# Taking the matmuls on constants out ahead of the transposes of the first four heads

## What was changed

The two lines that issue these matmuls go: two ahead of the transposes of head 0, two for head 1, one for head 2, one for head 3. The waits around them stay. The other calls of `keep_warm` in the kernel stay too.

```diff
                 else:
                     pe.wait_ge(S["pT_done"], h - 1)
-                if h < 4:
-                    keep_warm(2 if h < 2 else 1, ident, cst0[:, 0:TOK], PT_BANK[h % 2])
                 pe.wait_ge(S["p_done"], TT * (h + 1))
```

## The program it belongs to

```python
attn = jnp.einsum('bqc,bkc->bqk', qf * scale, kf)
attn = attn.reshape(B * nh, H, W, H, W) + rel_h[:, :, :, :, None] + rel_w[:, :, :, None, :]
attn = jax.nn.softmax(attn.reshape(B * nh, H * W, H * W), axis=-1)
o = attn @ vf
```

## Where the time went without the edit

| | |
|---|---|
| median of 3 runs | 177.89 us (176.4 to 178.7) |
| the profiled execution's own time | 178.92 us |
| its span | 177.1 us |
| PE busy | 161.2 us, 91% of the span |
| PEld (weight loads) busy | 138.7 us, 78% |
| DVE busy | 120.8 us, 68% |
| ACT busy | 91.7 us, 52% |
| POOL busy | 90.2 us, 51% |
| mean granted clock of PE | 0.969 |
| chain that ended last: PE, DVE, DMA, ACT | 75%, 10%, 6%, 3% |

### Its profile

How to read it: one execution, slowest core, us unless ns; L and a number is a source line. 1 busy time by engine, 2 the same in 40 slices (tenths; PEclk the granted TensorE clock), 3 DMA queues, 4 the chain that set the end, 5 groups by cost and what they waited for, 6 DMA issues and landing times.

```text
span 177.1 us, 2904 instructions
## 1 busy us (share of the span) xinstructions
PE 161.2 (91%) x1003; PEld 138.7 (78%) x1003; DVE 120.8 (68%) x284; ACT 91.7 (52%) x216; POOL 90.2 (51%) x113
## 2 busy tenths in 40 slices
PE   7699399899999997299999999999799999999993
PEld 5378157468878885078899889799799999999992
DVE  0648959968767786826657764638469967978753
ACT  2125221768677776036579873537536376752600
POOL 4399993747658438703245649200956168380000
PEclk9999969999999999858999999999999999999998
DMA  5970013003810000053000026004446777420001
GB/s 165 282 210 0 2 57 116 29 6 74 291 76 0 4 0 0 0 185 131 2 0 4 2 51 261 0 4 140 182 169 163 222 243 197 140 114 2 4 0 44
DMA packets 6158, 15.81 MB, mean 89 GB/s; under 512 B 1368, under 2 KB 3456, under 8 KB 6144
## 3 DMA queue, kind: packets, MB, share of 16 engines
q1 hardware_dynamic: 5856, 15.17, 27.1%
q10 hardware_dynamic: 288, 0.45, 0.8%
HBM read 14.62 MB, written 0.96 MB: 88 GB/s over the span
## 4 chain that ended last, share of the span: by engine, by line
PE 75%; DVE 10%; DMA 6%; ACT 3%; POOL 2%; issue 1%; SPq 1%; ACTq 0%; DVEq 0%; POOLq 0%
PE bank L1285 15%; PE bank L1309 9%; PE bank L1071 6%; PE bank L983 5%; PE bank L1310 4%; PE bank L1172 4%; PE bank L951 4%; DMA cols<-in_cols 3%; PE bank L1059 3%; PE bank L1044 3%; DVE lnw L777 3%; DVE acc L629 2%; DMA wraw<-in_wexp 2%; PE bank L1141 2%; PE bank L1205 2%; PE bank L1179 2%
## 5 line engine op out<-in xcount | busy, mean ns | idle before, releaser
L333 POOL TENSOR_TENSOR wsplit<-wraw,wsplit 128x768 fp32r<-128x768 f32 (+2 forms) x18 | 35.3, 1980 | 30.4 <-ACT wsplit L406 18.3
L1285 PE MATMUL bank<-xparts,wsplit 128*128 128x256 f32 x240 | 31.0, 285 | 1.0 <-ACT wsplit L406 0.9
L1285 PEld LDWEIGHTS bank<-xparts,wsplit 128*128 128x128 f32 x240 | 29.4, 191 | 1.7 <-ACT wsplit L406 1.2
L1309 PE MATMUL bank<-wsplit,parts 128*128 128x384 f32 x96 | 27.7, 358 | 0.0
L406 ACT ACTIVATE wsplit<-wraw 128x1536 fp32r<-128x1536 f32 (+1 forms) x16 | 20.9, 1325 | 10.4 <-PE bank L1310 7.3
L320 POOL TENSOR_TENSOR attn<-relt 128x256 f32<-128x256 f32 x24 | 18.6, 799 | 12.9 <-DVE nmax L721 9.5
L1310 PE MATMUL bank<-wsplit,parts 128*128 128x192 f32 x96 | 24.0, 250 | 0.0
L582 ACT ACTIVATE parts<-bank 128x512 fp32r<-128x512 f32 x24 | 14.3, 597 | 13.5 <-PE bank L1285 13.4
L1310 PEld LDWEIGHTS bank<-wsplit,parts 128*128 128x128 f32 x96 | 18.3, 191 | 0.0
L1309 PEld LDWEIGHTS bank<-wsplit,parts 128*128 128x128 f32 x96 | 18.1, 188 | 0.0
L923 DVE SCALAR_TENSOR_TENSOR x<-bank,tokw,x 128x192 f32<-128x192 f32 x32 | 13.2, 417 | 7.0 <-PE bank L1310 6.1
(11 more groups left out here) (191 smaller groups left out, 317.4 us busy)
## 6 DMA issues: line engine op xcount, KB each, us to landing
wraw<-in_wexp SPq DMA_DIRECT2D x8, 768.0 KB, 5.0
wraw<-in_wexp SPq DMA_DIRECT2D x8, 576.0 KB, 4.9
cst<-in_cst SPq DMA_DIRECT2D x1, 544.0 KB, 7.8
rel_products<-ubuf SPq DMA_DIRECT2D x2, 248.0 KB, 2.0
wqkv<-in_wqkv SPq DMA_DIRECT2D x1, 432.0 KB, 5.8
cst<-in_cst ACTq DMA_DIRECT2D x1, 376.5 KB, 4.8
w1cat<-in_w1cat SPq DMA_DIRECT2D x1, 336.0 KB, 7.0
wout<-in_wout SPq DMA_DIRECT2D x1, 288.0 KB, 3.0
```

The costliest lines, as they stand in the source:

```text
L333: pool.tensor_tensor(w[:, 1, a:b], wraw[0:p, e % 2, a:b], w[:, 0, a:b].bitcast(fp32), ALU.subtract).then_inc(S[done], 1)
L1285: last = mm(halves(UP_BANK[u % 4], TOK)[:, i, :], wt, x[:, :], start=(n == 0), stop=(n == len(terms) - 1))
L1309: mm(y, h_hi[:, e % 2, hh, t], w[:, :, c], start=(hh == 0), stop=False)
```

## On the chip

New time over old: 1.079, so slower.

Without the constants the kernel takes 191.83 us (median of 4 runs, 190.83 to 192.97) against 178.29 us before (median of 4, 176.4 to 178.73): 1.079 times as long, 95% interval 1.072 to 1.087. The forecast was 176.4 us. One caution for all that follows: the granted clock is not the same in every execution, so the kernel before itself took 176.11 to 187.73 us in the 14 runs beside the experiments, at mean granted clocks from 0.978 to 0.916, and a ratio with an interval compares the faster runs of two kernels while a median takes all runs. The four runs of the changed kernel had mean clocks of 0.864 to 0.880.

A forecast was written before the change was run, and what follows sets the result against it. TensorE was taken as the bound where the change acts; of 2.98 us removed, some 1.5 us is carried to the end after waits for probabilities and last keys: 177.9 - 1.5 = 176.4 us, between 174.9 and 178.2.

The forecast's parts named there:

- The sum: Head loop, TensorE pacing: of 2.98 us removed, some 1.5 us is carried to the end, 177.9 - 1.5 = 176.4 us.
- the 2.98 us removed: Constants on TensorE's chain ahead of the transposes of heads 0 to 3: 1.06 + 1.06 + 0.43 + 0.43 us.
- the transposes of heads 1 and 2 then wait for their exponentials: Head loop: head 1's transposes win 1.6 of 2.12 us; head 2's, which started at 44.35, win 1.4 us.
- a late selection of the last keys: After head 3: VectorE, near full, has the last keys ready only at about 47.2, giving back about 0.3 us.
- the strongest way to the other side: Head loop: the granted clock falls, losing 3.1 us, giving 179.5 us; slower by over 2% had chance 0.07.
- The evidence against a fall: Before the first constants: clock stayed at 1.00 over 34 to 36 us with TensorE busy 1.32 of 2.00 us.
- the gaps of half a microsecond: Head loop: idle gaps of about half a microsecond that open on TensorE let the granted clock fall.
- The price: Loss if the clock falls: 3.1 us, as in the stretch from 70 to 80 us at mean clock 0.69.

## Looking back

### Why the prediction was wrong

**The main cause.** Without the constants TensorE's granted clock fell from 1.00 (2.4 GHz) to 0.50 (1.2 GHz) at about 38 us, and nothing in the head loop brought it back until 75.5 us. A head's turn on TensorE, which sets the pace there, took 3.58 us instead of 2.01. From the place of the first constants to the output projection it took 42.53 us instead of 28.23, 14.30 us more. In an execution in which four such constants stood ahead of the head loop and none ahead of any head's transposes, and in which the clock held, the same stretch took 64.02 - 37.40 = 26.62 us. So the clock cost 42.53 - 26.62 = 15.9 us, and what the removal saved was 28.23 - 26.62 = 1.6 us.

**The sum was right, for a clock that holds.** The forecast was that of the 2.98 us removed some 1.5 us come back, because the transposes of heads 1 and 2 then wait for their exponentials. At full clock 1.6 us came back, with gaps of 0.49 and 0.34 us in front of those transposes. That it agrees so well is partly luck: some 0.3 us was to be lost to a late selection of the last keys, but there TensorE waited for nothing; about 0.2 us was lost instead where the transposes behind the second gap took 0.63 us in the chain of waits and not 0.44. None of this had any weight in the outcome.

**The step that failed is the clock.** The forecast let it stand at 1.00 without the constants. It named a falling clock as the strongest way to the other side and priced it at 3.1 us, as in the stretch from 70 to 80 us; that came to 179.5 us, above its own range but still within 2%, and anything slower by over 2% had a chance of 7 in 100. What the clock cost was 15.9 us. Three things were wrong in that step.

- The evidence against a fall: the clock had stayed at 1.00 over 34 to 36 us with TensorE busy 1.32 of 2.00 us. That was one execution, and the constants followed 2.6 us later. With five constants put late, ahead of head 5, and the work up to the first transposes unchanged, the clock fell at about 34.7 us. In the four profiled kernels with nothing added ahead of the loop or of heads 0 and 1 it fell between 34.7 and 39.7 us, and in the other four it held there. No trace of the kernel before shows a fall in this stretch; whether its slowest run (187.73 us, mean clock 0.916) had one is not shown.
- The cause named for a fall: the gaps of half a microsecond. With four constants ahead of the loop the clock stayed at 1.00 through gaps of 0.49 and 0.34 us, and with head 0's constants alone through a gap of 0.45 us; with the constants of heads 2 and 3 alone it fell at about 39.42 us, ahead of the gap that ends at 40.29, and with the five late ones at 34.7 us, ahead of any head's transposes. In the changed kernel fall and gap lie together (37.98 us, within the idle time that ends at 38.24), which is why that trace alone suggests the gap. So such a gap was neither needed for a fall nor enough for one; that it adds to one is not ruled out. The idle time of TensorE earlier, ahead of the loop, does not tell the executions apart either: it was 0.37 to 0.69 us in those where the clock fell, and none to 0.69 us in those where it held.
- The price: it was taken from a dip of some microseconds in which TensorE was busy for only 5.70 of 10 us. This one lasted 37.6 us, in a loop that TensorE paces. TensorE was shown busy 36.76 of the 37.00 us from 38 to 75, and its clock did not rise. The Trainium skill, page "TensorE: Matmul & The Clock Gate", section "What's actually happening", says that the array's clock is throttled by default and that activity releases it. The traces agree in that the clock came back behind added work (below); against it, TensorE was shown busy for these 37 us and its clock stayed at 0.50.

**What the constants did.** They brought a fallen clock back. With all six in place it held throughout the loop in the profiled execution, and the lowest mean clock of 14 runs was 0.916, against 0.864 to 0.880 without any. Put back ahead of heads 2 and 3 alone, they ended the fall after some 7 us, and all four runs took 179.42 to 182.47 us. Put back ahead of head 0 alone, three runs took 174.31 to 177.90 us and one 193.80. Five of them late, at head 5, ended a fall that had lasted since 34.7 us: the clock was up 3 us after they began, the heads behind them ran at full clock without any more of them, and the kernel took 187.83 us. So the loop kept a high clock (2.01 us a turn without constants from head 4 on, in the kernel before) and equally a low one.

**It is not that they are plain matmuls.** Ten, ten, four and four transposes of a constant in their places gave 179.82 us, no difference shown from before (ratio 1.016, 0.983 to 1.048), and 25 transposes at head 5 raised the clock from 0.50 to 1.00 within 1.5 us of their start. The Trainium skill, page "TensorE: Matmul & The Clock Gate", section "Part 4: PE-mode transpose", says that the full clock doesn't engage for transposes. By that the transposes should have left the clock at 0.50, which is estimated at 192 + 5 = 197 us; the kernel with 25 of them took 188.37 us, and the measurement decides.

**What stays open.** Why the loop's own mix at half clock (scores on 32 rows, values, transposes) does not raise the clock, while constants or transposes in an unbroken row do. In the changed kernel the last scores end in the chain of waits at 71.73 us, only values, transposes and the sums' rows follow, and the clock rises at about 75.54: the scores may be what is in the way, but no run took them out. Why the clock falls between 34.7 and 39.7 us in one execution and not in the next of the same kernel is open too. How often each kernel falls is known from 4 runs a kernel only.

### What to carry to other kernels

Matmuls on constants that lie on the critical path are not to be priced by their own durations alone: ask what the granted clock was behind them, and what the following stretch costs at half clock (here a turn of 3.58 instead of 2.01 us, some 16 us lost against 1.6 saved). A dip of the clock need not end by itself: here it lasted 37.6 us, nearly to the end of a loop that TensorE paces; with five constants or 25 transposes in a row in the middle of the loop it ended there. So look for such work before you assume a short dip. Whether fewer constants pay is not shown (with two of six three runs took 174.31 to 177.90 us and one 193.80); only a larger set of runs shows how often the clock then falls.

### What was not expected of the hardware

The same work of the later heads, with TensorE busy throughout in both, ran at 1.00 in one kernel and at 0.50 in the other: the clock depended on what came before it. Transposes raised and held the clock as matmuls on constants did. And one program's executions differ: with two constants at head 0 the four runs had mean clocks of 0.990, 0.980, 0.970 and 0.865, and took from 174.31 to 193.80 us.
